# One run of 64 probs-by-values matmuls per set instead of four runs of 16

## The edit

The function `attend` loses its parts: it issues all 64 matmuls of a set at the first of the four steps in which they were spread. The lags of what follows a set (output, projection, statistics) shrink by three steps, so the output of set 14 and projection 6 of a batch come into the loop of steps, and one PSUM bank of the next batch's front is waited for through another semaphore. The matmuls, their operands and their number stay the same.

```diff
--- before.py
+++ after.py
@@ -469,7 +469,7 @@
     T_LAG = 2
     R_LAG = HG - 1 + T_LAG
     AV_LAG = R_LAG + 1
-    O_LAG = AV_LAG + HG
+    O_LAG = AV_LAG + 1
     W_LAG = O_LAG + 1
     S_LAG = W_LAG + 3
     POOL_SHARE = 3
@@ -565,14 +565,14 @@
                 ring.append(("recip", (i - R_LAG) // HG))
             if i >= W_LAG + HG * (SETS - NT) and (i - W_LAG) % HG == 0:
                 ring.append(("proj", (i - W_LAG) // HG - (SETS - NT)))
-        ring += [("proj", NT - 2), ("proj", NT - 1)]
+        ring.append(("proj", NT - 1))
 
         def ring_bank(kind, n):
             return RING_BANK + ring.index((kind, n)) % RING
 
 
 
-        qk_banks = [ring_bank("recip", SETS - 1), O_BANK, ring_bank("proj", NT - 2), ring_bank("proj", NT - 1),
+        qk_banks = [ring_bank("recip", SETS - 1), O_BANK, ring_bank("odd", STEPS - 1), ring_bank("proj", NT - 1),
                     RING_BANK, RING_BANK + 1, O_BANK, RING_BANK + 2]
 
         def taken_before(bank, f):
@@ -904,11 +904,9 @@
                         take_odd(i - T_LAG)
                     if i >= S_LAG + HG * (SETS - NT) and (i - S_LAG) % HG == 0:
                         statistics(b, (i - S_LAG) // HG - (SETS - NT))
-                output(SETS - 2)
                 if not last:
                     x1_low(b + 1, 0)
                     x1_low(b + 1, 1)
-                residual(NT - 2)
                 output(SETS - 1)
                 if not last:
                     x1_low(b + 1, 2)
@@ -971,8 +969,10 @@
                         pe.wait_ge(recipT_ready, at(after, SETS, SETS))
                     elif f == 1:
                         pe.wait_ge(o_ready, at(after, SETS, SETS))
+                    elif f == 2:
+                        pe.wait_ge(odd_taken, at(after, STEPS, STEPS))
                     else:
-                        pe.wait_ge(h_ready, at(after, NT, NT - 3 + f))
+                        pe.wait_ge(h_ready, at(after, NT, NT))
                 outs, cols = slice(g * P, (g + 1) * P), slice(half * BANK, (half + 1) * BANK)
                 for dc in range(DC):
                     terms = split_terms(w_hi[:, WQ + which, dc, outs], w_lo[:, WQ + which, dc, outs],
@@ -1056,21 +1056,18 @@
                                  recip_wide[:].rearrange("p h d -> p (h d)"),
                                  ident[:]).then_inc(recip_turned, 1)
 
-                def attend(s, part):
-                    if part == 0:
-                        if s >= 1:
-                            pe.wait_ge(o_ready, at(b, SETS, s))
-                        pe.wait_ge(even_taken, at(b, STEPS, HG * (s + 1)))
-                        pe.wait_ge(odd_taken, at(b, STEPS, HG * (s + 1)))
-                    tiles = range(NT)[part * NT // HG:(part + 1) * NT // HG]
-                    for kt in tiles:
+                def attend(s):
+                    if s >= 1:
+                        pe.wait_ge(o_ready, at(b, SETS, s))
+                    pe.wait_ge(even_taken, at(b, STEPS, HG * (s + 1)))
+                    pe.wait_ge(odd_taken, at(b, STEPS, HG * (s + 1)))
+                    for kt in range(NT):
                         for hh in range(HG):
                             head = HG * (s // NT) + hh
                             ins = pe.matmul(psum[hh * HD:(hh + 1) * HD, O_BANK, 0:P],
                                             v[:, kt, head * HD:(head + 1) * HD], probsT_of(s)[:, hh, kt, :],
                                             start=(kt == 0), stop=(kt == NT - 1))
-                    if part == HG - 1:
-                        ins.then_inc(av_done, 1)
+                    ins.then_inc(av_done, 1)
 
                 def project(t, chunks=range(DC)):
                     if chunks[0] == 0:
@@ -1094,16 +1091,12 @@
                         turn_recip((i - R_LAG) // HG)
                     if i >= W_LAG + HG * (SETS - NT) and (i - W_LAG) % HG == 0:
                         project((i - W_LAG) // HG - (SETS - NT), range(0, DC // 2))
-                    if i >= AV_LAG:
-                        attend((i - AV_LAG) // HG, (i - AV_LAG) % HG)
+                    if i >= AV_LAG and (i - AV_LAG) % HG == 0:
+                        attend((i - AV_LAG) // HG)
                     if i >= STEPS and not last:
                         turn_x1(b + 1, i - STEPS)
 
-                attend(SETS - 1, 0)
-                attend(SETS - 1, 1)
-                project(NT - 2)
-                attend(SETS - 1, 2)
-                attend(SETS - 1, 3)
+                attend(SETS - 1)
                 if not last:
                     turn_x1(b + 1, 2)
                     turn_x1(b + 1, 3)
```

## What the kernel has to compute

```python
# layer 1
x = _layernorm(x + (einsum('bnd,do->bno', einsum('nm,bmd->bnd', adj, x), W0) + b0))
# layer 2, 8 heads of 32 features
q, k, v = (x @ Wq + bq), (x @ Wk + bk), (x @ Wv + bv)          # reshaped to (b, n, 8, 32)
scores = einsum('bqhd,bkhd->bhqk', q, k) / sqrt(32)
scores = scores + (1.0 - adj)[None, None] * -1e9
attn = softmax(scores, axis=-1)
out = einsum('bhqk,bkhd->bqhd', attn, v).reshape(b, n, 256) @ Wo + bo
x = _layernorm(x + out)
```

## The kernel as it stood

| What | us |
|---|---|
| device time, median of 3 runs (lowest, highest) | 1621.16 (1619.9, 1621.8) |
| span of the profiled execution, first to last instruction (its own device time is not listed) | 1617.2 |
| TensorE matmul, weight load, busy | 1543.8 (95%), 1229.9 (76%) |
| VectorE, ScalarE, GpSimd, busy | 1256.5 (78%), 1049.3 (65%), 296.8 (18%) |
| probs-by-values matmuls (line 1069), x8192, busy | 326.5 |
| transposes of probs (line 1048), x4096, busy | 531.6 |
| scores (line 1021), x1024, busy | 376.7 |
| mask and row extreme (line 855), x512, busy, mean of one | 630.8, 1.232 |
| four steps in the first half of a batch: score starts at 803.14 and 811.70 | 8.56 |
| four steps in the second half of a batch: mask starts at 711.57 and 720.83 | 9.26 |
| one statistics instruction (line 833) in the second half | 0.42 |

### One profiled run, no edit

One profiled execution on the slowest core, in us unless ns is written; L12 is line 12 of the kernel. 1 busy time (PEld: TensorE's weight loads), 2 busy tenths in 40 slices (PEclk: granted clock), 3 DMA queues, 4 the chain that ended last, 5 costly groups with the idle time before them and its releaser, 6 DMA issues.

```text
span 1617.2 us, 42825 instructions
## 1 busy us (share of the span) xinstructions
PE 1543.8 (95%) x15936; PEld 1229.9 (76%) x15936; DVE 1256.5 (78%) x2548; ACT 1049.3 (65%) x1880; POOL 296.8 (18%) x429
## 2 busy tenths in 40 slices
PE   8999996999989999999899989999999999999996
PEld 7888885777867787777677777777777777777775
DVE  5543344998779887998699869996998699968996
ACT  4222112887578766876688758875887588757874
POOL 6223321110211012200220022002210210021001
PEclk9999998999999999999999999999999999999999
DMA  5113135400170008000710063004400350025000
GB/s 198 53 56 101 52 104 130 106 2 2 45 193 2 2 5 231 4 2 2 179 59 2 2 152 86 2 2 124 114 2 2 91 147 2 2 61 149 2 2 28
DMA packets 64717, 101.14 MB, mean 63 GB/s; under 512 B 7536, under 2 KB 50160, under 8 KB 64496
## 3 DMA queue, kind: packets, MB, share of 16 engines
q1 hardware_dynamic: 61040, 88.76, 20.2%
q0 software_dynamic: 3456, 9.44, 2.4%
HBM read 31.07 MB, written 16.78 MB: 30 GB/s over the span
## 4 chain that ended last, share of the span: by engine, by line
PE 72%; DMA 3%; SPq 3%; DVE 3%; issue 2%; ACT 1%; DVEq 0%; ACTq 0%; POOL 0%
PE psum L1048 26%; PE psum L1021 20%; PE psum L1069 18%; PE psum L981 4%; PE psum L990 3%; DMA k_parts<-probsT 3%; SPq L611 3%; PE psum L958 1%; DVE psum L855 1%; PE psum L1055 1%; DVE probsT L821 1%; ACT probsT L738 0%; ACT x L738 0%; ACT probs L779 0%; DVE stats L833 0%
## 5 line engine op out<-in xcount | busy, mean ns | idle before, releaser
L855 DVE CUSTOM_DVE_ANT_0 psum<-psum,mask 128x1024 f32<-128x1024 f32 x512 | 630.8, 1232 | 137.0 <-PE psum L1021 123.9
L779 ACT ACTIVATE probs<-psum,far 128x1024 f32<-128x1024 f32 x512 | 571.4, 1116 | 183.8 <-DVE far L855 181.3
L1048 PE MATMUL psum<-ident,probs 128*128 128x128 f32 x4096 | 531.6, 272 | 0.0
L1048 PEld LDWEIGHTS psum<-ident,probs 128*128 128x128 f32 x4096 | 476.8, 140 | 63.0 <-issue 2.2
L1021 PE MATMUL psum<-k_parts,q_parts 96*128 96x512 f32 x1024 | 376.7, 449 | 37.4 <-DMA k_parts<-probsT 26.9
L868 DVE COPY probsT<-psum 128x512 f32<-128x512 f32 x512 | 348.2, 680 | 12.4 <-PE psum L1048 12.4
L1069 PE MATMUL psum<-probsT,v 128*32 128x128 f32 x8192 | 326.5, 278 | 1.6 <-DVE fT_hi L882 0.7
L772 ACT ACTIVATE probsT<-psum 128x512 f32<-128x512 f32 x512 | 303.1, 592 | 27.5 <-PE psum L1048 22.2
L1021 PEld LDWEIGHTS psum<-k_parts,q_parts 96*128 96x128 f32 x1024 | 155.8, 190 | 141.9 <-issue 119.2
L1069 PEld LDWEIGHTS psum<-probsT,v 128*32 128x32 f32 x8192 | 193.4, 109 | 83.0 <-issue 72.1
L693 POOL TENSOR_TENSOR recip_wide<-recip,ones 128x128 f32<-128x128 f32 x128 | 51.3, 401 | 732.5 <-DVE recip L873 732.5
(11 more groups left out here) (89 smaller groups left out, 1552.1 us busy)
## 6 DMA issues: line engine op xcount, KB each, us to landing
k_parts<-probsT SPq DMA_DIRECT2D x96, 128.0 KB, 3.4
q_parts<-q_staged SPq DMA_DIRECT2D x96, 128.0 KB, 2.6
k_parts<-x SPq DMA_DIRECT2D x96, 128.0 KB, 2.5
q_parts<-probsT POOLq DMA_DIRECT2D x72, 128.0 KB, 4.6
xin<-in_x SPq DMA_DIRECT2D x8, 1024.0 KB, 6.7
x_rows<-h SPq DMA_DIRECT2D x8, 1024.0 KB, 8.7
x<-x_rows SPq DMA_DIRECT2D x8, 1024.0 KB, 8.0
h<-x_rows SPq DMA_DIRECT2D x8, 1024.0 KB, 5.5
```

The lines of the kernel that those rows point to most:

```text
L779: act.activation(probs[:, i % 2], slot(i), ACT.Exp, bias=far[:, i:i + 1], scale=-1.0, accum_out=sums[:, i // HG, i % HG:i % HG + 1]).then_ ...
L855: dve.tensor_tensor_reduce(slot(i), slot(i), mask[:, i // HG % NT, :], 1.0, FAR, ALU.add, ALU.min, far[:, i:i + 1]).then_inc(masked, 1)
L1048: ins = pe.transpose(psum[:, ring_bank(kind, i), t * P:(t + 1) * P], probs[:, i % 2, kt * P:(kt + 1) * P], ident[:])
```

## A guess before measuring

TensorE set the pace before; the new loop runs through run, masks and exponential. Loops lose about 0.9 us a batch, its end gains 1.2: net -3 us in all, so 1618 us, 1604 to 1634 in 8 of 10 cases.

## On the chip

Run time went up by 4.0%.

The changed kernel takes 1685.46 us (1684.86 to 1687.95 in four runs), the kernel before 1621.48 us beside it. The ratio is 1.0403, with a 95% interval of 1.0388 to 1.0417: 64 us slower, 51 us above the top of the forecast range. The span grew from 1617.2 to 1685.8 us. The mean granted TensorE clock is 0.981 of full speed against 0.984, 0.3% less, which is far too little for 4% more time.

The account below looks back on a forecast made before the run.

Parts of the forecast that it names:

- Loop of the first half of a batch: First-half sets: run, next scores, two masks and exponential sum to 8.77 us against 8.56 before, about 0.2 slower.
- The run itself: Probs-by-values matmuls on TensorE: 64 in one run take an estimated 0.58 + 3 x 0.43 = 1.87 us.
- Loop of the second half: Second-half sets: the first-half loop plus statistics takes 9.14 us against 9.26 before, 0.12 faster.
- the statistics: Second half of a batch: statistics add some 0.37 us to the loop.
- End of the batch: Last set no longer waits 0.37 us for the bank, two or three breaks go: about 1.2 us gained.
- TensorE saves ... some 0.6 us a set: Fewer breaks around probs-by-values runs save TensorE some 0.6 us a set, most of which can't be kept.
- The strongest way to the other side: Starved mask-exponential loop costs 0.1 us a set more than summed, batch end gives back little: about 1634 us.

## Review

### Why the prediction was wrong

Main cause: the lag of the output projection, which the change shortens by three steps along with the run of 64. In the sets with a projection (a set is four steps, with one pass of 64 probs-by-values matmuls) TensorE then has to wait for GpSimd and for VectorE before it can issue the next scores, and such a set took 10.04 us against 9.26 before. With the run of 64 and the early output kept, but projection, residual and statistics put back to their old lag, the set took 9.16 us and the kernel 1638.86, 18 us over the kernel before; with the short lag it is 64 us over. So 46 of the 64 us come from the short lag, and the run of 64 by itself costs the other 15 to 18 (1634.66 us with the run alone and every lag as before).

- Loop of the first half of a batch, "8.77 us, against 8.56 before": right. The prediction added up scores to the end of the run, the next scores to their mask, that mask to the next, and that mask through its exponential to the scores two steps on. This chain takes 8.87 us. The miss of 0.10 lies in the leg before the run, 1.66 where 1.53 was taken. The run itself cost 1.88 us where 1.87 was estimated. TensorE, the pace-setter before, now waits in this half for probs, and VectorE for the run.

- Loop of the second half, "9.14 against 9.26: 0.12 faster": this is the step that failed. It measured 10.04, 0.78 slower. The prediction took the same four legs, 3.40, 0.92, 1.80 with 0.37 for the statistics, and "that mask through its exponential to the scores two steps on, 2.65". The first three measured 3.41, 0.93 and 2.08; the last one measured 3.61. With the short lag those scores wait for more than probs. In the order in which TensorE is given its work, two things stand ahead of them. One is the second half of the projection, which needs the low part of the output from GpSimd. The other is the transpose of the reciprocals: its PSUM bank, one of three in rotation, was used last by the projection and is free only when VectorE has added the residual, which stands behind the mask of the same step, the third mask of the loop. That way it is 1.80 us from the second mask to the third and 1.81 through the third, the residual and the transpose to the scores. With the old lag the bank goes to a later transpose of probs; that one still waits 0.47 us for the residual, but the scores behind it come 2.65 us after their mask, as forecast.

- The diff showed the bank ring and the lags, and the prediction priced only the statistics of what they moved. Which transpose next takes the bank was not followed.

- The profile after points only to GpSimd: TensorE's weight loads idle 1.38 us in most such sets, until GpSimd has made the low part of the output. With GpSimd's order exchanged that wait was gone and the sets still took 10.03 us; the wait for the residual, which ends almost at the same time, held the scores as long, 3.61 us behind the mask in both kernels. It now showed, with 41.6 us in 48 waits. With the residual moved ahead of the mask as well, the leg was back at 2.65 and the sets took 9.49. Over the kernel before, each time as measured beside it, the steps are 64 us, 57 with GpSimd's new order, 35 with the residual moved as well, and 18 with the old lag. The Trainium skill's page Perfetto Trace Analysis, section Optimization Strategy, says that a gap that repeats on the engine that should be full can mean that there is not enough SBUF or PSUM for the next tile; the trace with GpSimd's order exchanged agrees, with 0.81 to 1.12 us in front of the reciprocals' transpose in each of 48 sets.

- What is left of 9.49 against 9.16 at the old lag is the statistics instruction, which the short lag puts between the two masks of the loop (2.08 against 1.75 us). This term the prediction had, with 0.37 us.

- End of the batch, "about 1.2 us gained": the time from the last mask to the next batch's first fell by 0.75 us, and the wait for the bank of the set before is gone. But the work had only moved forward: the second set of a batch, where half a set's matmuls fell before and a whole run falls now, grew by 0.95 us, and the last three steps of a batch by 1.30. The prediction had no term for these.

- "TensorE saves ... some 0.6 us a set" by fewer breaks: right in kind; the size can't be read from the changed kernel, where TensorE waits. The weight loads show breaks of 0.17 us where the tile changes from 128*128 to 128*32 and of 0.20 where it changes from 128*32 to 96*128, and none between the reciprocals' transpose (128*128) and scores (96*128), 0.13 us apart at 738.23 and 738.36, the length of one load. The Trainium skill's page TensorEngine Tiling (Array Packing), section Key Properties, says that changing the tiling mode drains TensorE; the breaks agree with it. With two runs of 32 a set instead of four of 16, lags untouched, the kernel took 1595.27 us, ratio 0.9852 (0.9836 to 0.9869): the saving is kept where the run is short enough for the mask and exponential of two score slots to go on meanwhile. The weight loads of scores then waited 18.4 us for probs in the whole kernel, as before (18.2). With one run of 64 alone they waited 105.2: the same two slots starve.

The strongest way to the other side was stated as the starved mask loop, at 1634 us. That is what the run of 64 alone costs (1634.66), with the 0.1 us more a set in the first half that it names. In the second half that kernel's 9.17 us came near the forecast 9.14 by luck: the statistics are not in its loop, and a wait of 0.40 us for VectorE's copy is, of which the prediction had no word. The cost of the short lag lay outside it.

What stays open: how the 0.40 us wait of the transposes for VectorE's copy, seen with old and new lags, could be taken out, and what two runs of 32 would reach without it. Neither was tried.

### What to carry to other kernels

When a change shortens lags, write down anew, for each rotating buffer, who takes it next and what the engine that frees it does first; a price for the moved work alone misses a wait on that engine. Grouping small matmuls of another tile shape saves their breaks, but only up to the run that the next engines can bridge with the buffers they have: here two runs of 32 were 1.5% faster than four of 16, and one run of 64 was 1.0% slower. And a wait that the profile names can hide a second one that ends at the same time: with GpSimd's order exchanged its wait was gone, and the sets stayed at 10.03 us.

### What was unexpected

Nothing of the chip itself: the run of 64 came within 0.01 us of the length worked out from runs of 16 and 32, and the granted clock stayed at 0.98 of full speed. Unexpected was that a longer run of TensorE work lowered its busy share from 95% to 89% while its own busy time fell from 1543.8 to 1506.5 us, and that the idle time listed for GpSimd (49.9 us before the matmuls of the projection) bought back only 7 to 9 us when it was removed, nearly all of it outside the sets that showed it.
